# Reordering loads, statistics and one evacuation in a fused eight-core transformer layer on Trainium2

## What was changed

Four edits. (1) GpSimd loads `bo` ahead of the W1 chunk and adds it before the rest; `b2` is loaded where `bo` was, and the two rows trade places in memory. (2) Q of block 2 is loaded at the head of block 0's transfers, as soon as block 0's attention has read the buffer, instead of behind the 16 loads of WfT. (3) ScalarE empties the bank of the first denominators at step 21 instead of step 22, ahead of the cast of the first norm's second half. (4) VectorE takes the first norm's statistics of the next block's first half after the second norm's gains, and GpSimd takes the third norm's reciprocal root ahead of the first norm's.

```diff
-        bob = VB(W + 32768, D)
+        bob = VB(W + 57344, D)
...
-        b2b = VB(W + 57344, D)
+        b2b = VB(W + 32768, D)
...
+        def q_in(sy, j):
+            sy.dma_start(qs[:, :, :, :], qt_d[j]).then_inc(s_q, 16)
...
         def pool_f(gp):
             gp.wait_ge(a_mem, 6)
+            gp.wait_ge(a_q, Q0)
+            gp.dma_start(bob[:, :], bob_d).then_inc(s_bo, 16)
             gp.wait_ge(a_k, T)
             for w in range(NCH):
                 gp.dma_start(w1_v[1][:, w, :],
                              w1_d[w * P:(w + 1) * P, D:2 * D]).then_inc(s_w1[1], 16)
-            gp.wait_ge(a_q, Q0)
+            gp.wait_ge(f_ks, 1)
             gp.dma_start(b2b[:, :], b2b_d).then_inc(s_b2, 16)
-            gp.wait_ge(f_ks, 1)
-            gp.dma_start(bob[:, :], bob_d).then_inc(s_bo, 16)
             gp.wait_ge(s_bo, 16)
             bo_add(gp, 0, 0)
             bo_add(gp, 0, 1)
...
         def sync_b(sy, i):
             if i == 0:
+                sy.wait_ge(b_at, 4)
+                q_in(sy, 2)
                 sy.wait_ge(s_qst[0], 32 * NG)
                 sy.wait_ge(s_qst[1], 32 * NG)
                 sy.dma_start(dsh2[:, :], dsh_d).then_inc(s_dsh, 16)
...
                 x_in(sy, i + 2, 0)
-                sy.wait_ge(b_at, 4 * (i + 2) if i >= 1 else 4)
-                sy.dma_start(qs[:, :, :, :], qt_d[i + 2]).then_inc(s_q, 16)
+                if i >= 1:
+                    sy.wait_ge(b_at, 4 * (i + 2))
+                    q_in(sy, i + 2)
...
                 u_rstd(gp, i - 1, 1)
+                x_rstd(gp, i - 1, 0)
                 if i + 1 < NSUP:
                     t_rstd(gp, i + 1, 0)
-                x_rstd(gp, i - 1, 0)
                 x_rstd(gp, i - 1, 1)
...
+                if c == 21 and far:
+                    den_out(sc, i + 2, 0, sbank[1])
                 if c == 22 and pre:
                     x1_cast(sc, i + 1, 1)
-                if c == 22 and far:
-                    den_out(sc, i + 2, 0, sbank[1])
...
                 u_stats(v, i - 1, 1)
+                u_gain(v, i - 1, 0)
+                xa(v, i - 1, 0)
+                u_gain(v, i - 1, 1)
             if pre:
                 t_stats(v, i + 1, 0)
             if post:
-                u_gain(v, i - 1, 0)
-                xa(v, i - 1, 0)
-                u_gain(v, i - 1, 1)
                 n_norm(v, i - 1, 0)
```

More of the change, by code:

```diff
@@ L698, in sync_f @@
             sy.wait_ge(a_q, Q0)
-            sy.dma_start(qs[:, :, :, :], qt_d[0]).then_inc(s_q, 16)
+            q_in(sy, 0)
             sy.dma_start(qs1[:, :, :, :], qt_d[1]).then_inc(s_q1, 16)
```

## The program it belongs to

```python
def layernorm(x, eps=1e-5): ...            # over the features, no gain
def attn_ref(src, ...):                    # linear attention, 16 heads of 64
    Q = elu(src @ Wq + bq) + 1
    K = elu(src @ Wk + bk) + 1
    V = src @ Wv + bv
    KV = einsum('bshd,bshm->bhdm', K, V)
    Z = 1 / (einsum('bshd,bhd->bsh', Q, K.sum(axis=1)) + 1e-6)
    o = einsum('bshd,bhdm,bsh->bshm', Q, KV, Z).reshape(b, s, 1024)
    x1 = layer_norm(src + o @ Wo + bo, g1, be1)          # the first norm
    y = gelu(x1 @ W1 + b1) @ W2 + b2                     # 1024 -> 4096 -> 1024
    return layer_norm(x1 + y, g2, be2)                   # the second norm
x = x + attn_ref(layernorm(x), ...)
n = layernorm(x)                                         # the third norm
x = x + (n @ weight.T + n.reshape(..., 16, 64).sum(-2) @ disha)
```

## Baseline

| what | value |
|---|---|
| median of the timed runs | 1665.56 us |
| lowest timed run | 1665.41 us |
| the profiled execution, its own time | 1666.88 us |
| the profiled execution, span of its slowest core | 1665.3 us |
| spans of the 8 cores | 1658.7 to 1665.3 us |
| mean granted TensorE clock of the cores | 0.978 to 0.98 |
| TensorE (PE) busy | 1542.7 us, 93% |
| VectorE (DVE) busy | 948.3 us, 57% |
| ScalarE (ACT) busy | 597.1 us, 36% |
| GpSimd (POOL) busy | 484.0 us, 29% |

### Its profile

How to read it: one execution, slowest core, us unless ns; L and a number is a source line. 1 busy time by engine, 2 the same in 40 slices (tenths; PEclk the granted TensorE clock), 3 DMA queues, 4 the chain that set the end, 5 groups by cost and what they waited for, 6 DMA issues and landing times.

```text
span 1665.3 us, 28100 instructions; the slowest of 8 cores (1658.7 to 1665.3 us)
## 1 busy us (share of the span) xinstructions
PE 1542.7 (93%) x9892; PEld 927.2 (56%) x9892; DVE 948.3 (57%) x1042; ACT 597.1 (36%) x1010; POOL 484.0 (29%) x438
## 2 busy tenths in 40 slices
PE   2699999998797999999999999999999999999995
PEld 1345445454364666666666666665666666665662
DVE  1576666656524574847557574846647484755314
ACT  0245455446422233333323333342323333342321
POOL 3465445452651222122121222222122222212101
PEclk9899999999898999999999999999999999999998
DMA  9766665558561102011111201111110201111011
GB/s 173 182 161 169 177 162 131 144 135 169 118 146 60 70 21 75 31 60 51 39 68 35 77 27 64 39 52 51 52 64 26 77 26 64 52 39 53 31 46 38
DMA packets 52183, 135.60 MB, mean 81 GB/s; under 512 B 5968, under 2 KB 14160, under 8 KB 52048
## 3 DMA queue, kind: packets, MB, share of 16 engines
q1 hardware_dynamic: 31408, 101.82, 17.6%
q0 software_dynamic: 14112, 25.70, 10.3%
q10 hardware_dynamic: 6528, 6.29, 1.5%
HBM read 117.53 MB, written 41.94 MB: 96 GB/s over the span
## 4 chain that ended last, share of the span: by engine, by line
PE 63%; DVE 20%; issue 7%; POOL 3%; DMA 3%; ACT 2%; DVEq 0%; SPq 0%; ACTq 0%; POOLq 0%
PE psH L1094 14%; PE psY L1075 13%; PE psY L444 13%; DVE arena L586 10%; PE psS L670 7%; PE psS L493 6%; PE psS L415 5%; DMA arena<-WfT 1%; DVE arena L603 1%; DVE arena L628 1%; DVE arena L620 1%; DVE arena L604 1%; PE psS L656 1%; POOL arena L638 1%; ACT arena L537 1%
## 5 line engine op out<-in xcount | busy, mean ns | idle before, releaser
L1094 PE MATMUL psH<-arena 128*128 128x256 bf16 x4096 | 533.2, 273 | 1.4 <-ACT arena L558 1.4
L1075 PE MATMUL psY<-arena 128*128 128x512 bf16 x2048 | 526.7, 379 | 0.4 <-DVE arena L598 0.4
L1000 ACT ACTIVATE arena<-psH,arena 128x256 bf16<-128x256 f32 x512 | 242.8, 474 | 789.2 <-PE psH L1094 786.6
L1094 PEld LDWEIGHTS psH<-arena 128*128 128x128 bf16 x4096 | 399.3, 98 | 131.8 <-issue 1.6
L1075 PEld LDWEIGHTS psY<-arena 128*128 128x128 bf16 x2048 | 200.5, 98 | 134.2 <-issue 2.2
L444 PE MATMUL psY<-arena 128*128 128x512 bf16 x1024 | 235.0, 384 | 17.4 <-DMA arena<-Wk 10.2
L586 DVE RECIPROCAL arena<-arena 128x512 f32<-128x512 f32 x56 | 187.4, 3346 | 75.6 <-ACT arena L576 75.6
L444 PEld LDWEIGHTS psY<-arena 128*128 128x128 bf16 x1024 | 99.9, 99 | 135.0 <-issue 24.7
L677 DVE TENSOR_TENSOR arena<-psS,arena 128x512 f32<-128x512 f32 x64 | 44.2, 690 | 171.7 <-PE psS L670 171.7
L502 DVE TENSOR_TENSOR arena<-psS,arena 128x512 f32<-128x512 f32 x60 | 41.5, 692 | 152.4 <-PE psS L493 151.8
L493 PE MATMUL psS<-arena 128*128 128x512 bf16 x480 | 114.7, 382 | 14.6 <-DVE arena L580 14.6
(11 more groups left out here) (113 smaller groups left out, 1445.2 us busy)
## 6 DMA issues: line engine op xcount, KB each, us to landing
arena<-x SPq DMA_DIRECT2D x64, 512.0 KB, 4.7
xb_s<-arena SPq DMA_DIRECT2D x32, 512.0 KB, 4.0
arena<-W POOLq DMA_DIRECT2D x64, 256.0 KB, 6.0
arena<-xb_s SPq DMA_DIRECT2D x32, 512.0 KB, 3.2
out<-arena SPq DMA_DIRECT2D x32, 512.0 KB, 2.7
arena<-qt_s SPq DMA_DIRECT2D x16, 512.0 KB, 3.2
qt_s<-arena ACTq DMA_DIRECT2D x24, 256.0 KB, 6.2
arena<-WfT SPq DMA_DIRECT2D x16, 256.0 KB, 2.8
```

Source lines behind the costliest of these rows:

```text
L1000: sc.activation(hT[n % 3][:, :], hbank[n % 2], AF.Gelu, bias=b1c[:, c:c + 1]).then_inc(b_g, 1)
L1075: ii = te.matmul(ybank[k], hT[n % 3][:, (k // 2) * P:(k // 2 + 1) * P], w2_v[c][:, (k % 2) * HALF:(k % 2 + 1) * HALF], start=(c == 0), sto ...
L1094: ii = te.matmul(hbank[n % 2], w1_v[c // NCH][:, w, (c % NCH) * P:(c % NCH + 1) * P], x1T[i % 2][:, w, :], start=(w == 0), stop=(w == NCH ...
```

## Measured

Change in run time: -2.5%.

The changed kernel takes 1623.98 us (median of four runs, 1623.17 to 1624.4), against 1665.91 us before: a ratio of 0.9749, 95% interval 0.9730 to 0.9768, about 41.9 us less. In part of the runs some cores were granted a lower clock (one of the four runs of the kernel before took 1904.81 us; the median of its other three is 1665.56 us), and where spans of cores are given for an experiment, those cores are left out.

A forecast was written before the change was run, and what follows sets the result against it. The prediction took TensorE, busy for 93% of the span, as the bound, with its own waits setting the end where the change acts. Terms: 15.6 + 14 + 9.5 - 1.5 = 37.6 us less, so about 1628 us, range 1619 to 1643.

The forecast's parts named there:

- The load of Q: Block 0: TensorE's 13.12 us wait for Q of block 2 and 2.5 us of slow matmuls go, 15.6 us.
- The evacuation a step sooner: In 13 blocks: reciprocals start about 2 us earlier, removing the attention's 1.1 us waits for the scaled Q, 14 us.
- The norm's order: Transposes' 14 waits of 0.75 us for normalized rows: about 0.8 us a block leaves the chain ahead, 9.5 us gained.
- The early bo: Two GpSimd additions fall among VectorE's work on KV and remove no TensorE wait; charged 1.5 us.
- The way to a slower kernel: GpSimd's later first-norm root and shared traffic hold VectorE up some 3 us in each of 14 blocks; about 1672 us.

## Looking back

### Why the prediction was right

The main cause of the 41.9 us is that TensorE no longer stands still at three places: once in block 0, for 13.12 us, for a transfer, and twice in nearly every later block for VectorE (13 waits of 1.1 us and 14 of 0.75 us). The same instructions run, TensorE is busy for 1539.5 us where it was 1542.7, and from the first feed-forward product to the end the kernel is 43.4 us shorter in the mean of the cores. The three edits that bear on those waits, each put alone into the kernel before, gave 15.0, 15.5 and 11.2 us, each known to some 2.5 us. That they add up to 41.7 us, as good as the measured gain, is in part luck. The traces tell it more closely. From the first attention product of block 1 to that of block 14, 13 periods, the kernel went from 965.0 to 937.6 us in the mean of the cores. With the evacuation alone it is 948.5 us and with the moves in the norms alone 954.1 us: 16.5 and 10.9 us, which together are the 27.4 us of the full change. The stretch ahead of these periods, from the first attention product of block 0, went from 80.9 to 65.8 us, and the early load alone gives 13.2 us of these 15.1.

- **The load of Q, 15.6 us predicted.** The prediction took the whole wait of 13.12 us and 2.5 us of slow matmuls behind it. Right in size: alone it gave 15.0 us. The trace shows both parts: the wait is gone, and the eight matmuls after it take 1.04 us instead of 1.92, the granted clock being 1.00 in a stretch where it had been 0.50. Not foreseen was that alone it opens a new wait at the start of block 1, of 1.07 to 1.88 us on the eight cores, since VectorE had used TensorE's standstill to finish the scaling of Q. With all edits that wait does not arise.
- **The evacuation a step sooner, 14 us predicted.** The prediction let ScalarE empty the denominators' bank about 2 us earlier, so that VectorE's four reciprocals and scalings, for which the attention waits, end sooner. Alone it gave 15.5 us. The chain to the scaled Q ends 3.2 us sooner: 2.2 us from the earlier start, and 1 us because an addition on GpSimd no longer falls on a scaling of Q, which took 2.00 us under it and takes 0.69 us free of it. Only 1.1 us were needed in a block; with all edits 2.6 us are slack.
- **The norm's order, 9.5 us predicted.** The prediction moved VectorE's statistics of the next block out of the chain ahead of the normalized rows, some 0.8 us a block, and took 14 waits of 0.75 us, cut a little. Alone the pair of moves gave 11.2 us, and the 14 waits are gone; in a middle block the normalization starts 7.26 us after the statistics of the second norm where it was 8.24 us, 1.0 us sooner. The prediction gave the gain to VectorE's move and saw in GpSimd's only a risk. The runs show that the pair carries it: with VectorE's move alone the cores needed 22 us more than before, because GpSimd then waited for the moved statistics ahead of the root that was urgent, and with GpSimd's move alone nothing could be told from the kernel before (ratio 0.9909 to 1.002).
- **The early bo, a cost of 1.5 us predicted.** The prediction let GpSimd's two early additions of bo hold up VectorE. That is in the trace (three operations of VectorE take 5.21 us under the additions, where two took 1.29 us without them), its price is not settled: with bo put back the ratio was 0.9732 (0.9713 to 0.9752), and with it 0.9749 (0.9730 to 0.9768).
- **The way to a slower kernel**, GpSimd's later first-norm root holding up VectorE, did not come: in a middle block of the changed kernel VectorE waits 0.53 us for that root, and no wait of TensorE hangs on it.

The sum came out 4.3 us too small, within the range. By stages the shortfall is all in the blocks, where the terms add up to 39.1 us and 43.4 us went. Most of it is in the two repeated waits: for them the prediction had 14 and 9.5 us, and the 13 periods alone became 27.4 us shorter. The step that was too small is taking each wait at its listed length. On core 0 before and the slowest core after, TensorE's idle time in these periods fell by 24.0 us, to 0.4 us, and its busy time by 3.5 us, from 940.8 to 937.2 us, for the same matmuls. Rows of a middle block show where the busy time goes, before and after:

```profile
774.59 1.03 PE L1075 MATMUL psY<-arena 128*128 128x512 bf16 x4
776.31 0.61 PE L656 MATMUL psS<-arena 128*128 128x128 bf16 x8 [0.69 <-DVE arena L650]
```
```profile
754.05 1.03 PE L1081 MATMUL psY<-arena 128*128 128x512 bf16 x4
754.91 0.61 PE L659 MATMUL psS<-arena 128*128 128x128 bf16 x8
```

Before, the transposes start 1.72 us after the start of the four matmuls ahead of them, and now 0.86 us after it. So the wait listed at 0.69 us cost 0.86 us: it is counted from the recorded end of the last matmul, and without a wait the next one starts 0.17 us ahead of that end. (The profile models the ends of matmuls.)

The Trainium skill, "SBUF — State Buffer", section "SBUF: two separate sides", says that VectorE and GpSimd share one pair of ports and that an operation of the one which needs it, VectorE's with two SBUF inputs among them, blocks the other for its whole length. The traces agree where two such operations meet (2.00 us against 0.69), and the reciprocal, which here has one input, keeps its 3.35 us under a GpSimd addition.

### What to carry to other kernels

Follow each short wait of the bounding engine back to what its producer did just before: here all three cures were an order of issue, with no work removed. An engine that is 30% busy can still hold the urgent result behind one that is not, so when an operation moves on one engine, move those that wait for it on the others too; half of such a move lost 22 us where both halves won 11. A long standstill hides short ones behind it, so cure the next wait in the chain in the same step. A wait can cost more than its listed length (0.86 us for 0.69 here), so compare starts in the two traces.

### What the runs showed of the hardware

- GpSimd's addition to one element per partition, the first step of a root, takes 0.21 us at its shortest, and 1.10 us when it starts under VectorE's gain over 1024 elements (1.26 us): in a block of the changed kernel the two ended together, at 752.44 and 752.36 us. Moving such a small operation moves it into or out of that shadow.
- After the standstill in block 0, 12 us with one matmul, the granted clock took time to come back (0.50 from 512 to 516 us, 0.90 in the mean from 512 to 540 us), while the 1.1 us waits of the later blocks left it at 1.00 in the mean from 540 to 1540 us.
